# Expert stage: one-hot tables, selection, sums and outputs of a tile moved into the next tile's turn, three table groups on ScalarE

**Profile.** The page is one execution under the profiler, slowest core; times in us unless marked ns, Lnnn a source line. Parts: engine busy times, 40 slices in busy tenths (PEclk is TensorE's granted clock), DMA queues, the critical chain, the costliest instruction groups (busy, mean ns, idle before and its releaser), DMA issues.

```text
span 5221.6 us, 69372 instructions
## 1 busy us (share of the span) xinstructions
PE 4256.2 (82%) x22138; PEld 2535.4 (49%) x22144; DVE 3830.2 (73%) x7971; ACT 2517.3 (48%) x4120; POOL 707.8 (14%) x349
## 2 busy tenths in 40 slices
PE   3999999999999999997699867898557565656563
PEld 2555555555555555553278634454234344434443
DVE  7788888888888888886332313343759999999998
ACT  1677777777777777774211222333032324242322
POOL 1122222222222222220200000000110101010100
PEclk7999999999999999998799978998777776777675
DMA  1000000000000000000200000001000000000000
GB/s 41 2 3 3 2 2 3 2 2 3 3 3 2 3 2 2 3 3 30 76 1 1 9 0 17 19 13 51 21 0 3 4 3 4 3 4 3 4 3 6
DMA packets 39757, 46.37 MB, mean 9 GB/s; under 512 B 19640, under 2 KB 29115, under 8 KB 38335
## 3 DMA queue, kind: packets, MB, share of 16 engines
q1 hardware_dynamic: 38896, 44.16, 2.7%
q10 hardware_dynamic: 720, 0.68, 0.0%
HBM read 36.02 MB, written 8.80 MB: 9 GB/s over the span
## 4 chain that ended last, share of the span: by engine, by line
PE 64%; DVE 29%; issue 3%; ACT 3%; DMA 1%; DVEq 0%; POOL 0%; SPq 0%; ACTq 0%; POOLq 0%
PE psum L1578 12%; PE psum L1589 10%; PE psum L1580 9%; PE psum L1579 9%; DVE arena L1365 4%; PE psum L1744 3%; DVE arena L1360 3%; PE psum L1564 3%; PE psum L1665 2%; PE psum L1664 2%; PE psum L1666 2%; DVE arena L1482 2%; DVE arena L1369 2%; DVE arena L1412 2%; PE psum L1777 2%
## 5 line engine op out<-in xcount | busy, mean ns | idle before, releaser
L1112 DVE SCALAR_TENSOR_TENSOR h_parts<-psum,h_parts 128x1024 fp32r<-128x1024 f32 x1024 | 1206.1, 1220 | 345.8 <-ACT h_parts L748 345.8
L748 ACT ACTIVATE h_parts<-psum 128x1024 fp32r<-128x1024 f32 x1024 | 994.9, 1024 | 556.5 <-PE psum L1564 556.5
L1578 PE MATMUL psum<-h_parts,w_parts 128*128 128x512 f32 x2044 | 900.1, 440 | 2.5 <-DVE h_parts L1112 2.5
L1580 PE MATMUL psum<-h_parts,w_parts 128*128 128x512 f32 x2044 | 809.4, 396 | 0.0
L1579 PE MATMUL psum<-h_parts,w_parts 128*128 128x512 f32 x2044 | 800.6, 392 | 0.0
L1119 DVE TENSOR_SCALAR arena<-psum,vec 128x512 f32<-128x512 f32 x1024 | 740.5, 750 | 2.7 <-PE psum L1580 1.2
L647 POOL TENSOR_TENSOR arena<-arena 128x1024 bf16<-128x1024 bf16 x256 | 488.4, 1908 | 1873.7 <-PE psum L1564 1205.8
L754 ACT ACTIVATE arena<-psum,vec 128x512 f32<-128x512 f32 x1024 | 699.4, 691 | 5.9 <-PE psum L1580 2.6
L1578 PEld LDWEIGHTS psum<-h_parts,w_parts 128*128 128x128 f32 x2044 | 382.0, 187 | 612.2 <-issue 450.8
L1589 PE MATMUL psum<-arena 128*32 128x512 f32 x4096 | 545.5, 605 | 0.9 <-ACT arena L754 0.9
L1580 PEld LDWEIGHTS psum<-h_parts,w_parts 128*128 128x128 f32 x2044 | 383.7, 188 | 90.3
(11 more groups left out here) (285 smaller groups left out, 5707.7 us busy)
## 6 DMA issues: line engine op xcount, KB each, us to landing
arena<-feature_parts SPq DMA_DIRECT2D x512, 2.2 KB
arena<-in_mlp_w SPq DMA_DIRECT2D x2, 4096.0 KB, 14.8
arena<-in_qkv_a SPq DMA_DIRECT2D x8, 768.0 KB, 4.4
arena<-in_x SPq DMA_DIRECT2D x4, 1024.0 KB, 9.9
position_bias<-arena SPq DMA_DIRECT2D x256, 16.0 KB
arena<-position_bias SPq DMA_DIRECT2D x8, 512.0 KB, 3.5
arena<-in_f_q_w SPq DMA_DIRECT2D x1, 4096.0 KB
out_x<-arena SPq DMA_DIRECT2D x16, 256.0 KB, 2.3
```

The lines of the kernel that those rows point to most:

```text
L748: nc.scalar.activation(h1[:, g % 2, 0, two, :], ps[:, two, :], ACT.Relu).then_inc(s_hi_done, 1)
L1112: nc.vector.scalar_tensor_tensor(h1[:, g % 2, 1, two, :], ps[:, two, :], 0.0, h1[:, g % 2, 0, two, :].bitcast(F32), ALU.max, ALU.subtract) ...
L1578: mm(z, w1p[:, 0, :], hi, start=True, stop=False)
L1580: mm(z, w1p[:, 1, :], hi, start=False, stop=True).then_inc(s_z2_done, 1)
```

**Timings so far.**

| what | value |
|---|---|
| time, median of 3 runs (lowest to highest) | 5224.32 us (5221.73 to 5226.63) |
| profiled execution: its own time, and its span | 5223.37 us, 5221.6 us |
| busy over the span: PE, DVE, ACT, POOL | 82%, 73%, 48%, 14% |
| one turn of the loop (L1340 at 4623.11 and at 4710.17) | 87.06 us |
| busy in 521 us of the stage, 4700 to 5221: PE, DVE, ACT, POOL | 299, 474, 155, 45 us |
| granted TensorE clock in the same stretch | 0.69 |
| queries of a tile on PE (L1857, L1859), 4625.57 to 4644.50 | 18.9 us |
| inner products of a tile on PE (L1910) | 3.7 us |
| eight groups of sums on PE (L1892), each | about 1.2 us |
| the queries' multiply and add on POOL (L687, L689), mean of one | 4509 and 4493 ns |
| DVE waits, 4300 to 5221: for the transposed picks (L1463); for the sums (L1475) | 10.2 us in 11; 11.7 us in 12 |
| DVE idle at a loop turn, put down to issue (L1340) | 21.6 us in 9 |
| last tile: picks on PE until the amounts are done on DVE (L1878 at 5193.91, L1489 from 5209.73 for 1.06) | 16.9 us |

**Computes.**

```
def ffn(hidden_states, Wq, bq, ln_g, ln_b, keys0, keys1, expert_down, expert_up):   # H, QD, K, PK = 8, 256, 16, 256
    q = (hidden_states @ Wq.T + bq).reshape(b, s, H, QD)
    q = (q - mu) / jnp.sqrt(var + 1e-05) * ln_g + ln_b              # mu, var over the last axis
    q0, q1 = (q[..., :HALF], q[..., HALF:])
    s0 = jnp.einsum('bshq,eq->bshe', _l2norm(q0), _l2norm(keys0))
    s1 = jnp.einsum('bshq,eq->bshe', _l2norm(q1), _l2norm(keys1))
    sc0, ix0 = jax.lax.top_k(s0, K)
    sc1, ix1 = jax.lax.top_k(s1, K)
    cs = (sc0[..., :, None] + sc1[..., None, :]).reshape(b, s, H, K * K)
    ci = (ix0[..., :, None] + ix1[..., None, :]).reshape(b, s, H, K * K)
    fs, pos = jax.lax.top_k(cs, K)
    fi = jnp.take_along_axis(ci, pos, axis=-1)
    w = jax.nn.softmax(fs, axis=-1)
    inner = jnp.einsum('bsd,bshkd->bshk', hidden_states, expert_down[fi])
    act = jax.nn.gelu(inner, approximate=False)
    return jnp.einsum('bshk,bshko->bso', act * w, expert_up[fi])
```

**Change tried.** Work of tile i - 1 (one-hot tables, sums, amounts, outputs) moves behind the start of turn i, in order of engines as the diff shows. VectorE builds five groups of tables and ScalarE three, in buffers of their own, laid where the first layer's buffer ended. The sums are read in four reductions. The queries' scale and shift leave GpSimd: ScalarE applies them as it copies the transposed queries; the squares are added up by small products on TensorE, and the inverse lengths, computed together with the inverse deviations of the next tile, scale the 256 best values found instead of the scores.

```diff
...
-ACT_GROUP = P // TG - 1
-SUM_BANKS = (4, 6, 7)
+DVE_GROUPS = 5
+ACT_GROUPS = P // TG - DVE_GROUPS
+SUM_BANKS = (4, 6, 7, 4)
...
+        with ExitStack() as early:
+            h1 = early.enter_context(nc.sbuf_tensor("h1_parts", [P, 2, 2, 4, BLK], F32R))
+        late = ctx.enter_context(nc.sbuf_tensor("late", [P, 8192], F32))
...
-            pool.wait_ge(s_d_in, 128)
-
-            def affine(t):
-                qb = QB.rearrange("p (h d) -> p h d", h=HEADS)
-                wide = [P, HEADS, 2 * P]
-                pool.wait_ge(s_qa_done, t + 1)
-                nc.gpsimd.tensor_tensor(qb, qb, LG.unsqueeze(1).broadcast_to(wide), ALU.mult).then_inc(s_qg_done, 1)
-                pool.wait_ge(s_qg_done, t + 1)
-                nc.gpsimd.tensor_tensor(qb, qb, LB.unsqueeze(1).broadcast_to(wide), ALU.add).then_inc(s_qn_ready, 1)
-
-            affine(0)
-            with pool.Fori(0, TILES - 1) as i:
-                affine(i + 1)
...
-            def squares(t):
-                act.wait_ge(s_qn_ready, t + 1)
-                for n in range(2 * HEADS):
-                    ins = nc.scalar.activation(QTS[:, n, :], QB[:, P * n:P * (n + 1)], ACT.Square, accum_out=sc[:, n:n + 1])
-                ins.then_inc(s_sq_done, 1)
-                act.wait_ge(s_sq_done, t + 1)
+            def affine_and_squares(t):
                 act.wait_ge(s_qt_mm, t + 1)
-                nc.scalar.copy(QTS.rearrange("p (n s) t -> p n (s t)", n=4), ps[:, 0:4, :]).then_inc(s_qt_out, 1)
+                turned = ps[:, 0:4, :].rearrange("p b (h a t) -> p a (b h) t", h=2, a=2)
+                for a in range(2):
+                    nc.scalar.activation(QTS.rearrange("p (h a) t -> p a h t", a=2)[:, a], turned[:, a], ACT.Identity,
+                                         scale=LG[:, a:a + 1], bias=LB[:, a:a + 1]).then_inc(s_qt_out, 1)
+                act.wait_ge(s_qt_out, t * 2 + 2)
+                nc.scalar.activation(QB.rearrange("p (n t) -> p n t", n=2 * HEADS), QTS, ACT.Square).then_inc(s_sq_done, 1)
...
             def scores(t, first=False):
 
-                act.wait_ge(s_rn_ready, t + 1)
                 if not first:
                     act.wait_ge(s_best_done, t)
                 for r in range(2):
                     act.wait_ge(s_sc_mm, t * 2 + (r + 1))
-                    for n in range(HEADS):
-                        s = HEADS * r + n
-                        ins = nc.scalar.activation(SC[:, s, :], ps[:, n // 2, PK * (n % 2):PK * (n % 2 + 1)], ACT.Copy, scale=sc[:, 16 + s:17 + s])
-                    ins.then_inc(s_sc_out, 1)
+                    nc.scalar.copy(SC[:, HEADS * r:HEADS * (r + 1), :], ps[:, 0:4, :].rearrange("p b (n e) -> p (b n) e", n=2)).then_inc(s_sc_out, 1)
+                    if r == 0:
+                        act.wait_ge(s_len_mm, t + 1)
+                        if not first:
+                            act.wait_ge(s_rn_ready, t)
+                        nc.scalar.copy(sc[:, 48:64], ps[:, 7, 0:2 * HEADS]).then_inc(s_len_out, 1)
+
+            def keep_numbers(i):
+
+                act.wait_ge(s_wt_mm, i + 1)
+                nc.scalar.copy(PICKA, ps[:, 5, 0:P]).then_inc(s_picka, 1)
 
             def one_hot(i):
 
-                act.wait_ge(s_wt_mm, i + 1)
-                nc.scalar.copy(PICKA, ps[:, 7, 0:P]).then_inc(s_picka, 1)
                 act.wait_ge(s_picka, i + 1)
...
+                for g in range(ACT_GROUPS):
+                    for t in range(TG):
+                        a = TG * (DVE_GROUPS + g) + t
+                        ins = nc.scalar.activation(OHA[g][:, t, :], IOTA, ACT.Abs, scale=-1.0, bias=PICKA[:, a:a + 1])
+                    ins.then_inc(s_abs_done, 1)
+                    act.wait_ge(s_abs_done, i * ACT_GROUPS + (g + 1))
+                    nc.scalar.activation(OHA[g], OHA[g], ACT.Relu, scale=-1.0, bias=v("one")).then_inc(s_oha_done, 1)
...
             def turn(i, first=False, last=False):
 
+                if not first:
+                    stage_row(i - 1)
                 if not last:
+                    act.wait_ge(s_in_mm, i + 1)
                     hidden(i + 1)
+                if not first:
+                    one_hot(i - 1)
+                gelu(i, first)
+                if not last:
                     normalise_queries(i + 1)
                 if not first:
                     write_out(i - 1)
-                stage_row(i)
                 if not last:
-                    squares(i + 1)
+                    affine_and_squares(i + 1)
                 exponentials(i)
                 if not last:
                     scores(i + 1)
-                one_hot(i)
-                if not last:
-                    gelu(i + 1)
+                keep_numbers(i)
...
-                rsqrt(nc, step, sc[:, 96:104], mv[:, :, 1], EPS, sc[:, 104:112], sc[:, 112:120])
+                return nc.vector.tensor_scalar(sc[:, 96:104], mv[:, :, 1], EPS, None, ALU.add)
+
+            def shifts():
                 nc.vector.scalar_tensor_tensor(sc[:, 120:128], mv[:, :, 0], -1.0, sc[:, 96:104], ALU.mult, ALU.mult).then_inc(s_qs_ready, 1)
 
-            def lengths(t):
-
-                dve.wait_ge(s_sq_done, t + 1)
...
+            def inverse_lengths():
+                nc.vector.tensor_scalar(sc[:, 104:120], sc[:, 104:120], 1e12, None, ALU.min).then_inc(s_rn_ready, 1)
+
+            def weights_and_one_hots(i):
+
+                dve.wait_ge(s_wt_mm, i + 1)
...
+                for g in range(DVE_GROUPS):
...
+            def sums(i, d):
+
+                dve.wait_ge(s_g_mm, i * 4 + (d + 1))
+                nc.vector.tensor_reduce(GS[:, 2 * TG * d:2 * TG * (d + 1), :], ps[:, SUM_BANKS[d], 0:2 * TG * 12].rearrange("p (t a e) -> p t e a", a=3, e=EL),
+                                        AX_X, ALU.add).then_inc(s_sum_done, 1)
+
+            def amounts(i):
+
+                dve.wait_ge(s_sum_done, i * 4 + 4)
+                dve.wait_ge(s_ai_done, i + 1)
+                nc.vector.tensor_tensor(AW, AI, GS.rearrange("p t e -> p e t"), ALU.mult).then_inc(s_a_ready, 1)
 
             def turn(i, first=False, last=False):
 
-                dve.wait_ge(s_sc_out, i * 2 + 2)
                 if not last:
                     normalise(i + 1)
+                if not first:
+                    weights_and_one_hots(i - 1)
+                dve.wait_ge(s_sc_out, i * 2 + 2)
+                step(nc.vector.tensor_copy(sc[:, 92:93], v("one")))
 
                 def others():
+                    if not first:
+                        for d in range(3):
+                            sums(i - 1, d)
                     if not last:
-                        query_stats(i + 1)
+                        ins = query_stats(i + 1)
+                    if not first:
+                        sums(i - 1, 3)
+                        amounts(i - 1)
+                    if last:
+                        dve.wait_ge(s_len_out, i + 1)
+                        rsqrt(nc, step, sc[:, 104:120], sc[:, 48:64], 0.0, sc[:, 0:16], sc[:, 24:40])
+                    else:
+                        step(ins)
+                        dve.wait_ge(s_len_out, i + 1)
+                        step(nc.vector.tensor_copy(sc[:, 104:120], sc[:, 48:64]))
+                        roots(nc, step, sc[:, 96:120], sc[:, 0:24], sc[:, 24:48])
+                        shifts()
+                    inverse_lengths()
 
                 best(H8, lambda j, k: VI[:, j // 2, 0, TOPK * (j % 2) + k:TOPK * (j % 2) + k + 8], lambda j: SC[:, j, :],
-                     lambda j, k: IX[:, TOPK * j + k:TOPK * j + k + 8], others)
+                     lambda j, k: IX[:, TOPK * j + k:TOPK * j + k + 8], before=others)
                 nc.vector.tensor_copy(VI[:, :, 1, :], IX.rearrange("p (h k) -> p h k", h=HEADS)).then_inc(s_best_done, 1)
                 dve.wait_ge(s_best_done, i + 1)
+                dve.wait_ge(s_rn_ready, i + 1)
+                found = VI[:, :, 0, :].rearrange("p h (a k) -> p h a k", a=2)
+                scale = sc[:, 104:120].rearrange("p (h a) -> p h a", a=2).unsqueeze(3).broadcast_to([P, HEADS, 2, TOPK])
+                step(nc.vector.tensor_tensor(found, found, scale, ALU.mult))
...
-                for g in range(ACT_GROUP):
-                    if g >= 2:
-                        sums(g - 2)
...
-                for g in range(ACT_GROUP - 2, P // TG):
-                    sums(g)
...
-            query_stats(0)
-            lengths(0)
+            step(query_stats(0))
+            roots(nc, step, sc[:, 96:104], sc[:, 0:8], sc[:, 24:32])
+            shifts()
             turn(0, first=True)
             with step.loop(TILES - 1, 1) as i:
                 turn(i)
             turn(TILES - 1, last=True)
+            weights_and_one_hots(TILES - 1)
+            for d in range(4):
+                sums(TILES - 1, d)
+            amounts(TILES - 1)
...
             def scores(t):
-                pe.wait_ge(s_qn_ready, t + 1)
+                pe.wait_ge(s_qa_done, t + 1)
                 for n in range(2 * HEADS):
```

(121 more changed lines are left out.)

4 lines of the change are left out of this document (removed).

**Predicted.** VectorE was taken as the limit, 87.06 us a turn: 13.0 us saved less a 3 us wait, net 10, 150 in fifteen turns. 5224 - 150 - 12 (first tile) + 9 (end) = 5071 us, 5035 to 5115 in 8 cases of 10.

**Effect.** The edit saved 3.5% of the run time.

The kernel after takes 5045.06 us (median, 5038.43 to 5045.96), against 5225.48 us: a ratio of 0.9653, with a 95% interval of 0.9636 to 0.967, about 180 us less. Its profiled execution has a span of 5043.7 us, against 5221.6 us.

What follows compares the result with a forecast made beforehand.

Steps and rivals of the forecast that it cites:

- The main cause: Expert stage: removing GpSimd's multiply and add of the queries frees VectorE's cast and half-sums, giving back 6.1 us a turn.
- the new wait for TensorE's sums: Each turn, VectorE asks for the previous tile's sums at about 30 us and waits about 3 us.
- The short steps: VectorE loses twelve inverse-root steps of 0.171 us with gaps of 0.03, 2.5 us a turn.
- Two tables on ScalarE: VectorE loses two of seven one-hot tables, 2.4 us a turn; ScalarE's three end at 28 us, in time.
- The fifteen turns: Expert stage: net 10 us saved a turn, 150 us in fifteen turns.
- Start and end: First tile loses GpSimd's 9 us and part of the squares (12 us); three ScalarE tables alone add 9 us at the end.
- The way to slower: Granted clock halves through the queries, ending 20 us later; turn 94 us against 87, kernel about 5325 us; slower 0.04.

**Why the prediction was right, and where it was short.**

The forecast was 5071 us, 5035 to 5115, faster; measured were 5045 us. The main cause was named with its size. One term of the sum, the idle time at VectorE's loop turn, was missing, and another, the new wait for TensorE's sums, was put too high.

**The main cause.** The largest part of the 180 us is that VectorE's cast and half-sums no longer stand beside GpSimd's two instructions of 4.5 us. The forecast priced this at 6.1 us a turn. With GpSimd's work left out of the kernel before, and nothing else changed, the cast fell from 2.17 to 0.29 us, the half-sums from 6.19 to 1.94 us, and the kernel from 5222.9 to 5125.3 us: 98 us, of which 15 x 6.1 = 92 are this term. In the trace of before the first of the nine half-sums starts 0.1 us after GpSimd's second instruction (4661.94, 4.49 us) and takes 4.54 us, until that is done; the eight others take 0.21 to 0.41 us, as when GpSimd rests. The Trainium skill, "SBUF — State Buffer", section "Who interferes with whom", says that VectorE and GpSimd share a pair of ports, that the one that comes second fully blocks, and that this meets VectorE instructions with two inputs in this memory, or in a mode that takes both ports, which a cast can use, but not one with a single input outside such a mode. By that rule the trace agrees, and so do the searches, which kept their 0.41 us.

**Removal or order.** The forecast put this gain down to the removal. The runs show that in the new order the removal was hardly needed: with the multiply and add given back to GpSimd in the kernel after, it took 5052.2 us, 7 us more, little beyond the spread of the two (5041.6 to 5054.8 and 5038.4 to 5046.0). There the statistics come before the second maximum search, so GpSimd works beside searches, and the cast grows by 1.0 us only. The same move made alone in the old kernel freed 5.0 us a turn and spent 3.3 of them on a wait for the queries, and gained 25 us in all (5228.2 to 5203.6 us). In the kernel after that place is reached later, because the tables of the previous tile stand ahead of the search and the previous tile's sums ahead of the statistics, and only the first tile waits for its queries there (2.0 us). Work from the previous tile fills the time until they are ready.

**The short steps.** The forecast took off twelve short steps of 0.171 us with gaps, 2.5 us a turn, because the inverse deviations and the inverse lengths are computed in one chain. With the two chains separate again the new kernel takes 33 us more, 2.2 us in each of 15 turns: near the forecast.

**Two tables on ScalarE.** The forecast counted the two groups of one-hot tables that left VectorE in full (2.4 us a turn), then took 3 us for a new wait for TensorE's sums. The two hang together. With seven groups on VectorE again the time was 5044.7 us, against 5045.1: of 2.3 us of tables a turn, 1.3 fall into time that VectorE otherwise waits for the sums, 0.9 lengthen the turn, and the end of the kernel, where ScalarE's three tables would stand alone, is 9.4 us shorter. The wait itself measured 1.8 us a turn, where 3 was forecast.

**The step that was missing.** The fifteen turns from the first search to the last cast were forecast 150 us shorter and became 182 us shorter (1327.1 to 1145.0 us). The forecast left out the idle time at the loop's start, which is put down to issue in the trace of before. It fell from 31.4 us in all, 2.4 a turn, to 7.1 us, 0.5 a turn: 24 us of the fifteen turns' gain. (The wait for the sums, 27 us in these turns where 45 were forecast, covers the rest of the 32.) It is a fetch of instructions: with 64 idle instructions put ahead of VectorE's loop, and the loop itself untouched, the kernel before took 5202.4 instead of 5222.9 us, its idle time at the loop was gone, and so were the five instruction packets a turn. The loop's 305 instructions, counted in the compiled program, begin at number 1758; shifted, they begin at 1822; in the kernel after there are 286, from 1710. The Trainium skill, "Runtime: NRT & Kernel Launch", section "Instruction fetch mechanics", says that most engines hold 512 instructions, refilled in blocks of 256, and that a branch taken to a target outside the two blocks held must first fetch it. By that rule the trace agrees, with 2.4 us for it: the loop from 1758 lies in three such blocks, the two others in two. So this part of the gain was a side effect of where the loop came to lie. A shift that leaves the loop in three blocks was not run, and what the 0.5 us are that stay in the kernel after, where no packet is seen, is not shown.

**Start and end.** The first tile's search starts 27.8 us after its statistics, 38.7 before: 10.9 us less, forecast 12. From the last picks to the amounts are 24.4 us, 16.9 before: 7.5 us more, forecast 9. The whole stage began 6.5 us later in the profiled execution of the kernel after (3779.4 against 3772.9), which the forecast had at nothing and no run explains; among the kernels run here it began anywhere from 3773 to 3781. That the 32 us gained beyond the forecast in the turns became 26 in the time is thus in part chance.

**The way to slower.** The forecast feared half the clock through the queries. They kept the full one: the granted clock was 1.00 from 4652 to 4669, and the queries took 16.5 us in every turn (L1894, first to last), against 17.2 to 18.5 before. The lower clock came elsewhere: 0.64 around the inner products (6.4 us in that turn, 4.8 to 6.4 over all, where it was 3.7 before) and 0.64 around the second half of the scores (4630 to 4638; 5.5 us, where 3.7 is the length at full clock). The longer inner products make part of the 1.8 us wait: in the run with GpSimd's work put back they were 1.0 us shorter in the mean, and that wait 0.7 us a turn shorter.

**Put together.** Over the fifteen turns from cast to cast VectorE works 152 us less. The runs that undo one part each give 92 us for GpSimd's work, 33 us for the two groups of tables and 27 us for the short steps (busy time alone). It idles 33 us less: 24 us at the loop's start, 12 us of waits for the transposed picks (13.9 to 1.5) and some 7 us of short gaps, less 11 us by which the wait for the sums grew (16.2 to 27.0). Outside these turns, from the stage's start to the first cast is 8.4 us shorter, from the last cast to the end 8.4 us longer, and the stage starts 6.5 us later. Added up, 184.5 + 8.4 - 8.4 - 6.5 = 178 us, the difference of the two spans. The new order by itself, with the tables and sums moved into the next turn and all else as before, was not run; the 12 us of waits that it takes away and the 11 us that it adds are read from the traces.

**What to carry to other kernels.**

When an instruction of the limiting engine has two lengths in one trace, as the half-sums had (6.19 us, and 1.94 in the last turn), look at what the other engines did beside it before counting what a change moves; either taking that work away or letting it fall beside instructions that it doesn't disturb gives the time back. Work moved off the limiting engine counts only as far as that engine isn't about to wait at the next step anyway. Idle time put down to issue at a loop's turn, with instruction packets in every turn, can depend on where the loop lies in the engine's program: here 64 instructions ahead of it took 31 us of idle time away, and cost about 7 us themselves.

**What the runs showed of the hardware.**

- VectorE's cast of 128x256 from uint32 to f32 and its f32 addition of two tensors in memory stand still beside a GpSimd instruction that works on such tensors (2.17 for 0.29 us; 4.54 us for the first of nine additions, 6.19 for 1.94 us in all); maximum and index searches do not (0.41 and 0.42 us, with GpSimd beside them or not).
- The same VectorE loop idled 2.4 us a turn, or not at all, depending on 64 instructions ahead of it.
- The 32 matmul instructions of a tile's inner products took 3.84 us (granted clock 1.00) in the seven turns where TensorE had finished its scores about 2 us before, and 4.8 to 6.4 us (granted clock 0.79 to 0.58) where 4.2 to 7.4 us with nothing but four transposes lay between.
